# Half of a float32 output projection becomes three packed bf16 parts, and the split work around it is put in another order

## The diff under test

The share of the first eight heads in the output projection was eight float32 matmuls over 96 columns. It becomes 24 bf16 matmuls: three parts of that half of Wo, against the three 16-bit pieces of the head outputs (33, 66 or 99 columns); VectorE sums the three products. ScalarE makes the first and second part of the half of Wo, VectorE the rest (in place) and the last part; GpSimd splits the head outputs. ScalarE also takes over both copies of half 0's weighted sums, and copies half 0's softmax sums in the layout of the heads, so that VectorE's reciprocal for them has 66 columns and not 264. The rests of w_q are made between the low parts of half 1, the parts of w_k sooner on ScalarE, and the maxima of half 1 are spread after tile 2 of half 0 and no longer after tile 4; the softmax sums and head outputs of half 0 come after tile 4 of half 1 and no longer after tile 5.

```diff
-        rs = place("rs", [P, HALVES, HC])
-        a_t = place("a_t", [P, KT, TP])
+        rs = place("rs", [P, HC])
+        a_t = place("a_t", [P, MPH, TP])
+        rs_own = place("rs_own", [P, MPH, TQ])
+        a_parts = place("a_parts", [P, PARTS, MPH, TQ])
+        y_half = place("y_half", [P, KT, TQ])
...
+        wo_parts = place("wo_parts", [P, PARTS, MPH, D], BF16)
...
             def sums(h):
 
                 if h == 0:
-                    pe.wait_ge(S["u_act"], 1)
-                    pe.wait_ge(S["u_dve"], 1)
+                    pe.wait_ge(S["u_act"], 2)
...
-                    pe.wait_ge(S["u_act"] if kt == 0 else S["u_dve"], 1)
+                    pe.wait_ge(S["u_act"], kt // 2 + 1)
...
             def output_half(h):
 
-                pe.wait_ge(in_w["wo"], 16)
+                if h == 0:
+                    pe.wait_ge(S["a_split"], 2)
+                    pe.wait_ge(S["wo_last"], 1)
+                    for m in range(KT):
+                        for part in range(PARTS):
+                            o = ps[:, 6, (m * PARTS + part) * TQ:(m + 1) * PARTS * TQ]
+                            for i in range(MPH):
+                                last = pe.matmul(o, wo_parts[:, part, i, m * P:m * P + P], upper(a_parts[:, 0:PARTS - part, i, :]),
+                                                 start=part == 0 and i == 0, stop=part == PARTS - 1 and i == MPH - 1)
+                    last.then_inc(S["y_mm"], 1)
+                    return
                 pe.wait_ge(S["a_set"], A_SETS[h])
-                if h == 0:
-                    pe.wait_ge(S["bv_added"], 1)
-                if h:
-                    pe.wait_ge(S["wo_centred"], MPH)
+                pe.wait_ge(S["wo_centred"], MPH)
                 for m in range(KT):
-                    bank = 6 if h == 0 else 7 if m < KT // 2 else 2
+                    bank = 7 if m < KT // 2 else 2
                     for i in range(MPH):
-                        kt = h * MPH + i
-                        last = pe.matmul(ps[:, bank, m * TP:(m + 1) * TP], w_sb["wo"][:, kt, m * P:m * P + P], a_t[:, kt, :],
+                        last = pe.matmul(ps[:, bank, m * TP:(m + 1) * TP], w_sb["wo"][:, MPH + i, m * P:m * P + P], a_t[:, i, :],
                                          start=i == 0, stop=i == MPH - 1)
-                    if m == KT - 1 or h and m == KT // 2 - 1:
+                    if m == KT - 1 or m == KT // 2 - 1:
                         last.then_inc(S["y_mm"], 1)
...
                 weighted(0, t)
                 if t == 1:
                     maxima_turned(1)
-                if t == 4:
+                if t == 2:
                     maxima_spread(1)
             for t in range(NKT - 2):
                 weighted(1, t)
-                if t == 5:
+                if t == 4:
                     sums(0)
                     sums(1)
                     head_outputs(0)
...
             probabilities(1, 0)
             high_parts(1, 0)
             probabilities(1, 1)
+            weight_part("w_k", 0, 0)
             high_parts(1, 1)
-            for pair in range(2, PAIRS, 2):
-                if pair == 4:
-                    sum_high(0)
-                probabilities(1, pair)
-                probabilities(1, pair + 1)
-                high_parts(1, pair // 2 + 1)
-            for half in range(2):
-                weight_part("w_k", 0, half)
+            probabilities(1, 2)
+            probabilities(1, 3)
+            weight_part("w_k", 0, 1)
+            high_parts(1, 2)
+            sum_high(0)
+            probabilities(1, 4)
+            probabilities(1, 5)
+            high_parts(1, 3)
+            probabilities(1, 6)
+            probabilities(1, 7)
+            act.wait_ge(in_w["wo"], 16)
+            act.activation(wo_parts[:, 0, :, :], w_sb["wo"][:, 0:MPH, :], ACT.Copy).then_inc(S["wo_first"], 1)
+            high_parts(1, 4)
+            weight_part("w_q", 1, 0)
             high_parts(1, SLOTS - 1)
             act.wait_ge(S["pv_mm"], PAIRS)
-            act.activation(u_sb[:, 0, 0:2, :], ps[:, 4:6, 0:HC], ACT.Copy).then_inc(S["u_act"], 1)
+            for o in (slice(0, MPH), slice(MPH, KT)):
+                act.activation(u_sb[:, 0, o, :], ps[:, 4 + o.start:4 + o.stop, 0:HC], ACT.Copy).then_inc(S["u_act"], 1)
+            weight_part("w_q", 1, 1)
             sum_high(1)
             for pair in range(SLOTS, PAIRS):
                 high_parts(1, pair)
-            for half in range(2):
-                weight_part("w_q", 1, half)
+            act.wait_ge(S["wo_rest"], 1)
+            act.activation(wo_parts[:, 1, :, :], w_sb["wo"][:, 0:MPH, :], ACT.Copy).then_inc(S["wo_second"], 1)
+            act.wait_ge(S["sum_mm"], 1)
+            for j in range(HPT):
+                o = slice(HD * j, HD * (j + 1))
+                act.activation(rs_own[o, :, :], ps[o, 5, 0:HC].rearrange("p (m j t) -> p m j t", m=MPH, j=HPT)[:, :, j, :],
+                               ACT.Copy).then_inc(S["sums_own"], 1)
             for half in range(2):
                 weight_part("f_r", 0, half)
             weight_part("w_k", 1, 0)
...
-            def softmax_sums(h):
-                dve.wait_ge(S["sum_mm"], h + 1)
-                link(dve.reciprocal(rs[:, h, :], ps[:, (5, 7)[h], 0:HC]))
-
             def own_heads():
 
+                dve.wait_ge(S["sums_own"], HPT)
+                link(dve.reciprocal(rs_own[:, :, :], rs_own[:, :, :]))
                 dve.wait_ge(S["o_mm"], 1)
                 for j in range(HPT):
                     o = slice(HD * j, HD * (j + 1))
-                    r = rs[o, 0, :].rearrange("p (m j t) -> p m j t", m=MPH, j=HPT)[:, :, j, :]
-                    dve.tensor_tensor(a_t[o, 0:MPH, 0:TQ], ps[o, 4:8:2, j * TQ:(j + 1) * TQ], r, ALU.mult).then_inc(S["a_set"], 1)
+                    dve.tensor_tensor(a_parts[o, 0, :, :], ps[o, 4:8:2, j * TQ:(j + 1) * TQ], rs_own[o, :, :], ALU.mult).then_inc(S["a_set"], 1)
 
...
             low_parts(1, 2)
             less_maximum(1, 3)
             sum_low(0)
-            for pair in range(3, SLOTS):
-                running_sum(1, pair)
-                if pair == SLOTS - 1:
-                    running_sum(1, SLOTS)
-                low_parts(1, pair)
+            running_sum(1, 3)
+            low_parts(1, 3)
+            running_sum(1, 4)
+            weight_rest("w_q", 0)
+            low_parts(1, 4)
+            running_sum(1, 5)
+            running_sum(1, 6)
+            weight_rest("w_q", 1)
+            low_parts(1, 5)
             running_sum(1, PAIRS - 1)
-            dve.wait_ge(S["pv_mm"], PAIRS)
-            dve.tensor_copy(u_sb[:, 0, 2:4, :], ps[:, 6:8, 0:HC]).then_inc(S["u_dve"], 1)
             sum_low(1)
-            for half in range(2):
-                weight_rest("w_q", half)
             low_parts(1, SLOTS)
-            dve.wait_ge(in_w["wo"], 16)
+            dve.wait_ge(S["wo_first"], 1)
+            wo_half = w_sb["wo"][:, 0:MPH, :]
+            dve.tensor_tensor(wo_half, wo_half, wo_parts[:, 0, :, :], ALU.subtract).then_inc(S["wo_rest"], 1)
             dve.tensor_reduce(wo_sum[:, :], w_sb["wo"][:, MPH:KT, :], AX_X, ALU.add).then_inc(S["wo_sum"], 1)
             low_parts(1, SLOTS + 1)
             for half in range(2):
                 weight_last("w_q", half)
-            softmax_sums(0)
-            dve.wait_ge(S["zero_set"], 2)
+            dve.wait_ge(S["sum_mm"], 2)
+            link(dve.reciprocal(rs[:, :], ps[:, 7, 0:HC]))
             own_heads()
-            softmax_sums(1)
+            dve.wait_ge(S["wo_second"], 1)
+            dve.tensor_tensor(wo_parts[:, 2, :, :], wo_half, wo_parts[:, 1, :, :], ALU.subtract).then_inc(S["wo_last"], 1)
             for half in range(2):
                 weight_rest("f_r", half)
             for half in range(2):
...
 
             dve.wait_ge(S["y_mm"], 1)
             dve.wait_ge(S["res_set"], 1)
-            dve.tensor_tensor(res[:, :, :], res[:, :, :], tokens(6), ALU.add).then_inc(S["res_half"], 1)
+            link(dve.tensor_reduce(y_half[:, :, :], sum_of_parts(6), AX_X, ALU.add))
+            dve.tensor_tensor(res[:, :, :], res[:, :, :], y_half[:, :, :], ALU.add).then_inc(S["res_half"], 1)
             for half in range(2):
                 weight_last("f_r", half)
             dve.wait_ge(S["res_half"], 1)
...
             key_rest(0)
             key_rest(1)
             pool.wait_ge(S["a_set"], HPT)
-            a = a_t[:, 0:MPH, 0:TQ]
+            a = a_parts[:, 0, :, :]
             pool.tensor_tensor(a, a, over(colt[:, BV, 0:MPH], TQ), ALU.add).then_inc(S["bv_added"], 1)
+            pool.wait_ge(S["bv_added"], 1)
+            pool.tensor_tensor(a_parts[:, 1, :, :], a, upper(a), ALU.subtract).then_inc(S["a_split"], 1)
+            pool.wait_ge(S["a_split"], 1)
+            pool.tensor_tensor(a_parts[:, 2, :, :], a_parts[:, 1, :, :], upper(a_parts[:, 1, :, :]), ALU.subtract).then_inc(S["a_split"], 1)
             key_rest(2)
             key_rest(3)
```

(17 more changed lines are left out.)

## What the kernel has to compute

```python
qh = (layernorm(x) @ Wq + bq)          # 16 heads of 32
kh = ctx @ Wk + bk
vh = ctx @ Wv + bv
attn = softmax(qh @ kh.T / sqrt(32))
x = x + (attn @ vh) @ Wo + bo          # cross-attention
x = x + head_mixing(layernorm(x))      # softmax over channels, per-token 32 x 32 products: W_Q, W_K, W_V
x = x + channel_mixing(layernorm(x))   # sigmoid(r) * (relu(k)^2 @ W_v.T), tokens mixed with the one before
```

## The kernel as it stood

| | before |
|---|---|
| time, median of 3 runs | 146.18 us (146.08 to 146.49) |
| profiled execution: its time, its span | 147.11 us, 145.3 us |
| spans of the 8 cores | 143.7 to 145.3 us |
| granted TensorE clock | 0.997 to 1.0 |
| TensorE busy | 139.2 us (96%) |
| VectorE busy | 115.6 us (80%) |
| ScalarE busy | 85.6 us (59%) |
| GpSimd busy | 16.5 us (11%) |

### Its profile

One profiled execution on the slowest core, in us unless ns is written; L12 is line 12 of the kernel. 1 busy time (PEld: TensorE's weight loads), 2 busy tenths in 40 slices (PEclk: granted clock), 3 DMA queues, 4 the chain that ended last, 5 costly groups with the idle time before them and its releaser, 6 DMA issues.

```text
span 145.3 us, 3087 instructions; the slowest of 8 cores (143.7 to 145.3 us)
## 1 busy us (share of the span) xinstructions
PE 139.2 (96%) x1262; PEld 136.1 (94%) x1262; DVE 115.6 (80%) x213; ACT 85.6 (59%) x146; POOL 16.5 (11%) x36
## 2 busy tenths in 40 slices
PE   7997999999999999999999999999999979999991
PEld 7996999999999999999999999999999969986991
DVE  0438283989789999888399999999979949888874
ACT  4254544968498487851476595346395466985700
POOL 5300000000000000030000002079500010220000
PEclk9999999999999999999999999999999999999999
DMA  7679999999300000007999900071343400000001
GB/s 101 211 208 368 298 351 310 333 322 329 142 2 5 0 0 0 5 0 234 234 311 282 377 9 5 0 246 43 119 174 90 201 0 5 0 0 5 0 5 36
DMA packets 4621, 19.47 MB, mean 134 GB/s; under 512 B 512, under 2 KB 1024, under 8 KB 2816
## 3 DMA queue, kind: packets, MB, share of 16 engines
q1 hardware_dynamic: 4608, 19.28, 41.2%
HBM read 19.15 MB, written 0.13 MB: 133 GB/s over the span
## 4 chain that ended last, share of the span: by engine, by line
PE 83%; DVE 6%; DMA 6%; issue 1%; SPq 1%
PE ps L484 10%; PE ps L478 10%; PE ps L413 10%; PE ps L417 10%; PE ps L421 10%; PE ps L479 10%; DMA ct_raw<-in_ctx_t 6%; PE ps L341 5%; PE ps L353 3%; PE ps L551 3%; PE ps L515 2%; PE ps L365 1%; PE ps L389 1%; PE ps L567 1%; DVE ct_lo L971 1%
## 5 line engine op out<-in xcount | busy, mean ns | idle before, releaser
L478 PE MATMUL ps<-p_hi,cr_hi 128*128 128x264 f32 x120 | 30.7, 287 | 0.0
L479 PE MATMUL ps<-p_hi,cr_lo 128*128 128x264 f32 x120 | 30.4, 284 | 0.0
L479 PEld LDWEIGHTS ps<-p_hi,cr_lo 128*128 128x128 f32 x120 | 22.7, 189 | 0.0
L478 PEld LDWEIGHTS ps<-p_hi,cr_hi 128*128 128x128 f32 x120 | 22.6, 188 | 0.0
L413 PE MATMUL ps<-qp_hi,ct_hi 128*128 128x264 f32 x120 | 19.7, 286 | 0.0
L748 ACT ACTIVATE sc<-ps 128x264 f32<-128x264 f32 x32 | 12.4, 390 | 12.2 <-PE ps L421 10.3
L484 PE MATMUL ps<-p_lo,cr_hi 128*128 128x264 f32 x120 | 19.5, 285 | 0.0
L417 PE MATMUL ps<-qp_hi,ct_lo 128*128 128x264 f32 x120 | 19.5, 284 | 0.0
L421 PE MATMUL ps<-qp_lo,ct_hi 128*128 128x264 f32 x120 | 19.4, 283 | 0.0
L484 PEld LDWEIGHTS ps<-p_lo,cr_hi 128*128 128x128 f32 x120 | 16.6, 189 | 0.0
L417 PEld LDWEIGHTS ps<-qp_hi,ct_lo 128*128 128x128 f32 x120 | 16.5, 188 | 0.0
(11 more groups left out here) (222 smaller groups left out, 247.6 us busy)
## 6 DMA issues: line engine op xcount, KB each, us to landing
cr_raw<-in_ctx_r SPq DMA_DIRECT2D x4, 1024.0 KB, 22.6
ct_raw<-in_ctx_t SPq DMA_DIRECT2D x2, 1024.0 KB, 15.5
wq_sb<-in_wq SPq DMA_DIRECT2D x4, 256.0 KB, 6.9
wkt_sb<-in_wkt SPq DMA_DIRECT2D x4, 256.0 KB, 8.5
ct_raw<-in_ctx_t SPq DMA_DIRECT2D x4, 256.0 KB, 8.6
ct_raw<-in_ctx_t SPq DMA_DIRECT2D x2, 512.0 KB, 11.4
w_q_sb<-in_w_q SPq DMA_DIRECT2D x1, 1024.0 KB, 7.1
w_k_sb<-in_w_k SPq DMA_DIRECT2D x1, 1024.0 KB, 10.7
```

The lines of the kernel that those rows point to most:

```text
L478: pe.matmul(o, cr_hi[:, t, d], hi, start=t == 0, stop=False)
L479: pe.matmul(o, cr_lo[:, t, d], hi, start=False, stop=False)
```

## Forecast, written ahead of the run

TensorE (96% busy) was taken as the bound, about to meet VectorE near the change. VectorE's final run would start 0 to 0.2 us sooner, TensorE waiting out the rest of its 0.8 us: 146.0 us, range 145.3 to 146.7.

## Measured

Run time went up by 1.3%.

The changed kernel took 148.34 us (median of 6 runs, 147.99 to 149.18) and the kernel before, beside it, 146.34 us. The ratio is 1.0128, 95% interval 1.0082 to 1.0174: slower by 1.3%, some 1.9 us, and outside the range of the prediction (145.3 to 146.7 us).

What follows compares the result with a forecast made beforehand.

Steps and rivals of the forecast that it cites:

- the output half would cost TensorE 0.92 us in place of 1.71 us: First output half on TensorE: 24 bf16 matmuls in some 0.92 us for sixteen passes in 1.71, freeing about 0.8 us.
- this saving would not reach the end: End of the kernel: TensorE waits for VectorE's gapless run from 109.01 us, so most of its 0.8 us is waited out.
- VectorE would reach the f_r rests 0.6 to 0.7 us sooner: VectorE ahead of the last w_k part: the f_r rests start and end some 0.6 to 0.7 us sooner.
- The step that failed: Chain f_r rest, ScalarE's f_r and w_k parts, last w_k part: it keeps the gain of 0.6 to 0.7 us.
- The added sum over three parts: VectorE ahead of the residual: a new sum of 0.56 us, taking back the gain of the chain before it.
- The way to the slower side that the prediction named: ScalarE's extra copies delay a high part and VectorE's w_q and w_o passes by 0.8 us: 146.8 us; slower, chance 0.20.

## Review

### Why the prediction was wrong

The main cause of the loss is a collision of GpSimd with VectorE that the prediction did not have in its books. The change puts two more small passes (the splits of the head outputs) on GpSimd, behind the pass that adds the bias and ahead of the last two w_k rests, at a time when VectorE runs passes with two SBUF inputs one after another. A rest is what is left of a weight when its first bf16 part is subtracted, and ScalarE needs it for the second part, VectorE for the last. Each small pass took 0.3 us against a reciprocal that reads PSUM; with a two-input pass of VectorE running it ends only behind that one: 1.33, 1.16 and 1.16 us. The w_k rests end at 107.21 us, ScalarE waits 2.32 us for them, VectorE 3.27 us for ScalarE, and TensorE 1.7 us for the residual add that stands behind VectorE's last w_k part. With the w_k rests alone put ahead of the three small passes the kernel took 149.86 us. The changed kernel with GpSimd's order kept, run beside it and differing from the change only in the place of half 0's head outputs, took 151.21 us, and the kernel before 149.87 us. With the two splits left out, the ratio to the kernel before fell from 1.0128 (1.0082 to 1.0174) to 1.0048 (1.0014 to 1.0082). And the two splits and a swapped reciprocal put into the kernel before, with its float32 projection, cost 0.86%; how much of that is the swap's was not measured.

Times since the first weighted sum count from 63.70 us in the trace before and from 62.59 us in the one after.

Step by step:

- That the output half would cost TensorE 0.92 us in place of 1.71 us was right: 0.89 us (24 matmuls at 37 ns each, where the 16 float32 passes took 107 ns each).
- That this saving would not reach the end, because VectorE runs without a gap from the residual add to the last scaled sums and TensorE waits for it, was right, and it is why the loss arrived nearly in full: the last scaled sums came 2.07 us later (54.78 against 52.71 us since the first weighted sum), the residual add 2.30 us. With the splits left out already, leaving out the 0.6 us sum over three parts as well took 0.84 us off the time (147.12 to 146.28 us), while TensorE's work stayed as it was. That kernel still has the cheaper matmuls and is level with the kernel before (ratio 0.9991, 0.9959 to 1.0023).
- That VectorE would reach the f_r rests 0.6 to 0.7 us sooner was right in sign and about right in size: since the first weighted sum they start 0.4 us sooner (101.28 - 62.59 = 38.69 against 102.77 - 63.70 = 39.07 us) and end some 0.8 us sooner.
- The step that failed: that the chain from VectorE's f_r rests over ScalarE's f_r and w_k parts to VectorE's last w_k part would keep this gain. The prediction left GpSimd out of that chain. ScalarE was through its f_r parts at 104.92 us and could have gone on. But its w_k part needs GpSimd's w_k rests too. They ended 3.2 us ahead of need before (103.58 against 106.80 us) and 2.3 us behind it after (107.21 against 104.92). Even with the splits left out they ended later than before the change, 43.13 against 39.88 us since the first weighted sum, but the slack of 3.2 us took up nearly all of that. The last w_k part came 1.58 us later and not 0.6 us sooner (45.75 against 44.17 us since the first weighted sum).
- The added sum over three parts was sized right, 0.57 us for the forecast 0.56. Of the 2.30 us by which the residual add came late (47.61 against 45.31 us since the first weighted sum), leaving out the splits took 1.49 (to 109.68 - 63.56 = 46.12, that trace's first weighted sum being at 63.56), the sum another 0.60 (to 108.25 - 62.73 = 45.52), and 0.21 us is left over. This remainder is the difference of two larger terms: VectorE starts its last w_q parts 0.7 us sooner than before the change, and then takes 14.13 us to the residual add in place of 13.21. In that stretch the w_q parts take 2.77 us in place of 2.35 and the f_r rests 3.43 in place of 3.03, both beside GpSimd passes.
- The way to the slower side that the prediction named, ScalarE's extra copies delaying VectorE's w_q and w_o passes by 0.8 us, is not what happened: VectorE's last w_q parts started 0.7 us sooner (31.40 against 32.10 us since the first weighted sum), and ScalarE stood idle for 2.32 us ahead of its last w_k part.
- The sooner softmax sums and head outputs are not the main cause: with them put back by one tile and nothing else changed the kernel took 151.21 us, ratio 1.0100 (1.0068 to 1.0132), with nearly the same waits in the trace.

That a pass of GpSimd that reads SBUF and a pass of VectorE with two SBUF inputs exclude each other was seen here in both directions. With VectorE's 264-column reciprocal moved behind the head outputs, the three GpSimd passes ran against it and took 0.30, 0.29 and 0.29 us; but then the w_k rest, first by 0.03 us, made VectorE's w_o part 2.22 us long in place of 1.23. The Trainium skill, "SBUF — State Buffer", section "Who interferes with whom", calls this an exclusive lock and says: "Issue order, not op shape, decides who blocks." By that rule, the trace agrees: the same three passes are short or long by what VectorE began before them, and the w_o part by what GpSimd began before it.

Not settled: the kernel with the reciprocal moved gained 0.8 us in its trace, in the stretch from VectorE's last w_q parts to the residual add (15.41 us in place of 16.21), and nothing in its time (ratio 1.0111). The interval (1.0062 to 1.0161) is too wide to say whether it gained. The changed kernel was not run again on the chips of the experiments, so the losses there are each taken against the kernel before. The kernel with the splits on another engine was not tried.

### What to carry to other kernels

Before giving "idle" GpSimd a small pass, look at what VectorE does at that moment, and at what stands behind the pass in GpSimd's list: here a 0.3 us pass against a stream of two-input VectorE passes took 1.2 us, and everything behind it in the list waited. Follow each operand of the critical chain to its producer, also where it came with 3 us to spare before; the slack of a side engine is a term of the sum. And where TensorE already waits for VectorE, time saved on TensorE was worth nothing here, while 0.6 us more of VectorE's work came into the end about in full.

### What the runs showed of the hardware that was not expected

- The profile counts the time in which a pass is held as busy time. GpSimd's scaling of two columns (128x2) is 0.22 us long in the trace before and 1.20 us in the one after, and the building of the mean weights is 3.27 us before and 1.00 after, for the same work. No idle time or wait shows in that view; the sign is a duration that differs from the same pass elsewhere, and a GpSimd pass that ends just behind one of VectorE's.
- With both engines' lists full, they mostly alternate: in the kernel without the splits two w_k rests took 4.25 us in place of 2.29, and VectorE's two f_r rests 3.43 us in place of the 2.35 us that its two w_q rests, of the same size, took before the change. But it is not always so. On all eight cores before the change the building of the mean weights, once started, waited while VectorE ran through three passes with two SBUF inputs: on the profiled core it started at 95.35 us and ended at 98.62, and those passes ran from 95.18 to 98.15 us. What decides between the two was not found.
